# A transformer layer on eight cores: first chunk of x and weights of k loaded ahead, 18 identity products, ten homes for probabilities, and another order of events

## The chip, the cores and the metric

One Trainium2 chip with eight NeuronCores on two dies (cores 0 to 3 and 4 to 7). All eight run the same program, each for its own 256 of the 2048 rows, with no exchange between them. The metric is the device time of the slowest core, in microseconds (us); lower is better.

## The reference

One layer over x of shape (1, 2048, 128) in fp32, with attention and a mixture of experts side by side on the same normalised input:

```python
xn = _layernorm(x, axis=-1)
x = x + attn(xn, Wq, Wk, Wv, Wo) + ffn(xn, gate_w, gate_b, sw1, sb1, sw2, sb2, w1, b1, w2, b2)

# attention: 16 heads of 64, 4 heads of k and v, causal
scores = jnp.einsum('bhqd,bhkd->bhqk', q, k) * scale + causal
out = jnp.einsum('bhqk,bhkd->bhqd', softmax(scores), v)   # then @ Wo.T
# ffn: one shared expert and 8 routed ones, the top 2 of the gate's softmax
h = gelu(jnp.einsum('td,edf->etf', t, w1) + b1[:, None, :])
y = jnp.einsum('etf,efd->etd', h, w2) + b2[:, None, :]
routed = jnp.einsum('te,etd->td', combine, y)             # plus the shared expert
```

## The kernel before

Each core takes every eighth row of x as its queries (xo, two tiles of 128 rows) and all of x as keys and values, in four chunks of 512 rows. It normalises both, transposes them on TensorE, and makes q, k and v. Attention runs in four groups: two pairs of kv heads by two halves of the queries. For each group the kernel first finds the maximum of each row of scores by a plain pass over the keys (M), turns the maxima into a row (R), and then makes the scores anew, with the maximum taken off, in 36 steps over all groups (S: scores, on TensorE; the exponential of them, on ScalarE; P: probabilities times v, on TensorE; B: the sum of probabilities, on GpSimd in the first three groups and on VectorE in the last). q and k are split into a high part (fp32r, copied by ScalarE) and a low part (made by VectorE or GpSimd: I for q, J for k).

There is no scheduler at run time. A text named ORDER lists events, and every engine's program walks the same list and issues its own share of each event. What an engine does is thus in the order of the list, and semaphores couple the engines. The letters: L statistics of a part of x, H and Z factors and normalising (Z1 on VectorE, Z2 and Z3 on GpSimd), X transposes (X-1 is xo, X0 to X3 the chunks), Q, K, V the projections (`Q0.2`: pair 0, part 2; `K1.0`: pair 1, chunk 0), W a copy of the mask, G and T the gate, F and Y the two products of the experts, C the transposes of the gate's weights, A the causal mask on probabilities, D the sum over keys, N its reciprocal, O the output product. `M2.0.4.1` is group 2, head 0 of the pair, query block 4, key chunk 1. PSUM banks are dealt out along the list as well: an event waits until the last user of its bank has been read.

A probability tile has one of nine homes, taken in turn: six in pT, and, once they are free, wq_sb, w1's tile and chunks 2 and 3 of x_sb. A step whose home is in use waits for the P and the B of that earlier step.

Input comes by one queue (SyncE): xo, chunk 0 of x, pair 0 of Wq, wkvg (Wk, Wv and the gate together), chunk 1, masks, w1, chunks 2 and 3, and the rest. VectorE normalises xo first. Until the first transposes TensorE runs 13 products of the identity with itself:

```python
pe.wait_ge(consts, 9)
for _ in range(WARM):
    mm(all_banks[7][:, 0:P], ident[:, :], ident[:, :], start=True, stop=True)
for e in ORDER:
    kind = e[0]

    for past in BEFORE.get(e, []):
        if kind != "P" or past[0] != "P":
            pe.wait_ge(*freed(past))
```

Of the kernel before, what the change touches and what calls it, by code (L numbers as in the profile page):

```python
# [36 lines left out]
NP = 9  # L37

WARM = 13
# [70 lines left out]
def events(text):  # L110
# [26 lines left out]
assert [e[1:] for e in KINDS["X"]] == [(c,) for c in range(-1, NC)]  # L137
# [76 lines left out]
def layer(nc, xo, x, wq, wkvg, w1b1, w2, b2, wo, masks, out):  # L214
# [4 lines left out]
    with ctx:  # L219
# [26 lines left out]
        junk = x_sb[:, NO:NO + CH, :].rearrange("p t d -> p (t d)")  # L246
# [44 lines left out]
        wkvg_in, w1_in, w2_in, wo_in, masks_in = map(sem, ("wkvg_in", "w1_in", "w2_in", "wo_in", "masks_in"))  # L291
# [84 lines left out]
        def _(sp):  # L376
# [141 lines left out]
        def _(act):  # L518
# [10 lines left out]
            for e in ORDER:  # L529
# [101 lines left out]
        def _(dve):  # L631
# [6 lines left out]
            def own_and_first_statistics():  # L638

                tiles, now = LNPARTS[0], LNPARTS[1]  # L640
# [15 lines left out]
                spread(now.start)
# [466 lines left out]
```

## Time and profile before

| | |
|---|---|
| median of 2 runs | 147.08 us (146.96 to 147.19) |
| profiled execution | 146.96 us |
| its span on the slowest core, from the first instruction to the last | 145.1 us (143.7 to 145.1 over the cores) |
| TensorE, share of the span with a product in flight | 95% |
| VectorE, ScalarE, GpSimd busy | 76%, 53%, 48% |

The profile is of the profiled execution on its slowest core, core 0. Products on TensorE are pipelined and their ends are modelled, so a busy share near 100% means that products follow each other, not that the array is at its peak. Times in the views count from the start of the span.

### The profile page before, as it was taken

What the parts mean: (1) busy time and instruction counts of PE and PEld (TensorE: products, weight loads), DVE (VectorE), ACT (ScalarE), POOL (GpSimd) and SP (SyncE); (2) the same over time, 40 slices, a digit from 0 to 9 for tenths busy, and PEclk for the clock granted to TensorE, in tenths of its full rate; (3) what the DMA queues carried; (4) which work ended last, traced back from release to release, by engine and by line L of the source; (5) the groups of instructions that cost most, each with busy time, mean ns of one, the idle gap of its engine ahead of it and who ended that gap; (6) DMA issues with size and microseconds to landing.
All of it is one profiled execution on the core that took longest, in us unless ns stands there. A gap on an engine that the chain in (4) does not pass through costs nothing.

```text
span 145.1 us, 2349 instructions; the slowest of 8 cores (143.7 to 145.1 us)
## 1 busy us (share of the span) xinstructions
PE 137.9 (95%) x752; PEld 94.7 (65%) x752; DVE 110.2 (76%) x274; ACT 76.3 (53%) x114; POOL 69.4 (48%) x64
## 2 busy tenths in 40 slices
PE   4989899999899999999999999999999999999983
PEld 4954778768748467665578548487775585875352
DVE  1579899969991889998479778988473598999641
ACT  4047789997577702260578525646452057564030
POOL 3000007079979997207980089999669960000000
PEclk9999999999999999999999999999999999999998
DMA  3799821074003030000003000030000000000000
GB/s 41 197 289 324 262 65 46 0 185 107 0 5 72 0 72 0 7 0 2 0 0 72 0 5 0 0 72 0 0 5 0 0 0 5 0 18 0 2 0 18
DMA packets 3757, 6.78 MB, mean 47 GB/s; under 512 B 665, under 2 KB 1314, under 8 KB 3746
## 3 DMA queue, kind: packets, MB, share of 16 engines
q1 hardware_dynamic: 3746, 6.64, 17.6%
q8 instruction: 6, 0.10, 0.3%
q14 instruction: 5, 0.04, 0.1%
HBM read 3.85 MB, written 0.13 MB: 27 GB/s over the span
## 4 chain that ended last, share of the span: by engine, by line
PE 75%; DVE 15%; DMA 5%; issue 1%; SPq 1%; ACT 0%; DVEq 0%
PE od L1043 20%; PE st L1030 10%; PE st L1031 10%; DVE part L812 8%; PE free L975 6%; DMA x_sb<-in_x 5%; PE free L1052 3%; PE od L1069 3%; DVE x_sb L816 2%; PE od L975 2%; PE free L1005 2%; PE free L960 2%; PE free L987 2%; PE od L952 2%; PE free L952 2%
## 5 line engine op out<-in xcount | busy, mean ns | idle before, releaser
L514 POOL TENSOR_TENSOR acc<-acc,pT 128x1024 f32<-128x1024 f32 (+7 forms) x20 | 34.1, 1708 | 10.4 <-PE od L1043 7.6
L615 ACT ACTIVATE pT<-st 128x1024 f32<-128x1024 f32 (+1 forms) x23 | 22.2, 970 | 26.5 <-PE st L1031 24.6
L1030 PE MATMUL st<-q_hh,k_hl 128*128 128x512 f32 (+4 forms) x96 | 33.2, 351 | 0.0
L1031 PE MATMUL st<-q_lm,k_h 65*128 65x512 f32 (+4 forms) x96 | 30.3, 342 | 0.0
L812 DVE TENSOR_REDUCE part<-free 128x1 f32<-128x512 f32 (+1 forms) x33 | 21.3, 676 | 3.7 <-PE free L975 3.6
L1030 PEld LDWEIGHTS st<-q_hh,k_hl 128*128 128x128 f32 x96 | 18.2, 190 | 5.2 <-issue 2.7
L1043 PE MATMUL od<-pT,v_sb 128*64 128x512 f32 (+7 forms) x128 | 21.4, 460 | 0.0
L975 PE MATMUL free<-k_hl,q_hh 128*128 128x512 f32 (+1 forms) x52 | 20.8, 434 | 0.3 <-ACT v_sb L587 0.2
L1031 PEld LDWEIGHTS st<-q_lm,k_h 65*128 65x128 f32 x96 | 18.2, 189 | 2.3 <-issue 0.2
L865 DVE TENSOR_TENSOR acc<-acc,pT 128x1024 f32<-128x1024 f32 (+6 forms) x11 | 11.2, 1017 | 4.4 <-PE od L1043 3.9
L1043 PEld LDWEIGHTS od<-pT,v_sb 128*64 128x64 f32 x128 | 8.0, 136 | 9.3 <-issue 7.6
L816 DVE CUSTOM_DVE_ANT_0 x_sb<-free,all_masks 128x256 f32<-128x256 f32 (+1 forms) x19 | 10.2, 537 | 3.2 <-PE free L975 1.8
L975 PEld LDWEIGHTS free<-k_hl,q_hh 128*128 128x128 f32 x52 | 9.4, 189 | 4.8 <-DVE part L812 1.9
L491 POOL TENSOR_TENSOR q_lm<-whole,q_hh 64x512 fp32r<-64x512 f32 x2 | 2.5, 1274 | 20.2 <-ACT whole L524 20.1
L812 DVE TENSOR_REDUCE part<-od 128x1 f32<-128x512 f32 x16 | 10.9, 684 | 0.5 <-PE od L975 0.4
L975 PE MATMUL od<-k_hl,q_hh 128*128 128x512 f32 (+1 forms) x21 | 9.4, 447 | 0.2
L514 POOL TENSOR_TENSOR acc<-acc,x_sb 128x1024 f32<-128x1024 f32 (+2 forms) x3 | 4.9, 1636 | 8.3 <-PE od L1043 8.1
L907 PE MATMUL free<-ident 128*128 128x128 f32 x26 | 5.8, 421 | 2.2 <-POOL ident L432 2.2
L636 DVE BATCH_NORM_STATS2 stats<-x_sb 128x6 f32<-128x128 f32 x18 | 4.0, 279 | 5.0 <-DMA x_sb<-in_xo 3.0
L873 DVE TENSOR_TENSOR minus<-free,guess 128x512 f32<-128x512 f32 (+1 forms) x5 | 2.8, 583 | 6.5 <-ACT guess L627 6.5
L907 PEld LDWEIGHTS free<-ident 128*128 128x128 f32 x26 | 5.6, 330 | 2.2 <-POOL ident L432 2.2
L438 POOL TENSOR_SCALAR x_sb<-x_sb,mv,rstd 128x128 f32<-128x128 f32 x8 | 6.7, 845 | 0.2 <-POOL q_lm L491 0.2
(187 smaller groups left out, 249.3 us busy)
## 6 DMA issues: line engine op xcount, KB each, us to landing
k_h<-k_hl SPq DMA_DIRECT2D x16, 128.0 KB, 2.3
x_sb<-in_x SPq DMA_DIRECT2D x4, 256.0 KB, 9.0
w_sb<-in_w1b SPq DMA_DIRECT2D x1, 580.5 KB, 9.7
w_sb<-in_w SPq DMA_DIRECT2D x1, 576.0 KB
wq_sb<-in_wq SPq DMA_DIRECT2D x2, 256.0 KB, 7.7
wo_sb<-in_wo SPq DMA_DIRECT2D x1, 512.0 KB, 11.2
q_hh<-q_hh SPq DMA_DIRECT2D x2, 256.0 KB, 3.4
wkvg_sb<-in_wkvg SPq DMA_DIRECT2D x1, 264.0 KB, 7.0
```

Of the source, the lines that this page charges most:

```text
L438: last = pool.tensor_scalar(x_sb[:, t, :], x_sb[:, t, :], mv[:, t, 0:1], rstd[:, t:t + 1], ALU.subtract, ALU.mult)
L514: pool.tensor_tensor(total, total, probs(u)[:, :, at:at + w], ALU.add).then_inc(pool_added, 1)
L615: nc.scalar.activation(probs(u)[:, :, lo:], st[u % 2][:, :, lo:], ACT.Exp, scale=SCALE).then_inc(exp_ready, 1)
L812: nc.vector.reduce_max(dst, bank(e)[:, 0:w], AX.X).then_inc(pre_used, 1)
L816: nc.vector.tensor_tensor_reduce(out=junk[:, 0:w], in0=bank(e)[:, 0:w], in1=score_mask[:, 2 * MK - w:], scale=1.0, scalar=NEG, op0=ALU.add ...
L865: nc.vector.tensor_tensor(total, total, probs(u)[:, :, at:at + w], ALU.add).then_inc(dve_added, 1)
L907: mm(all_banks[7][:, 0:P], ident[:, :], ident[:, :], start=True, stop=True)
L952: mm(bank(e), wk_sb[:, P * p:P * p + P], xnT[:, W * c:W * c + W], start=True, stop=True).then_inc(k_done, 1)
L975: last = mm(bank(e)[:, 0:w], q_hh[:, 2 * p + eo, P * b:P * b + P], k_hl[:, 2 * p + eo, W * k:W * k + w], start=True, stop=not by_pe)
L1030: mm(dst, k_hl[:, kv, keys], q_hh[:, kv, cols], start=True, stop=False)
L1031: last = mm(dst, k_h1[:, kv, keys], q_lm[:, kv, cols], start=False, stop=True)
L1043: last = mm(od[g % 2][HD * eo:HD * eo + HD, lo:W], v_sb[:, kt, HD * kv:HD * kv + HD], probs(u)[:, eo, at:at + w], start=u in FIRST, stop=u ...
```

## The change

Seven things are done at once.

- Chunk 0 of x is loaded ahead of xo, and VectorE's first function is rewritten: statistics and factors of chunk 0 first, xo's steps placed between them, chunk 0 normalised before xo. X0 stands ahead of X-1.
- wkvg is loaded in two transfers: Wk ahead of Wq, Wv and the gate behind it, with a semaphore each.
- 18 identity products instead of 13.
- Ten homes for probabilities instead of nine: chunks 0 and 1 of x_sb become a home.
- The scrap output of the masked maxima, which lay in chunk 0 of x_sb, lies in `minus`.
- The waits on transposed chunks are counted by place in the list, since X0 is now first.
- ORDER is another list of the same events (243 of TensorE's in both).

```diff
-NP = 9
-
-WARM = 13
+NP = 10
+
+WARM = 18
...
-    L0 L1 X-1 L2 Q0.0 X0 H0 I0.0 H1 H2 Q0.1 K0.0 Q0.2 H3 H4 W Q0.3 Z1 J0.0 X1 I0.1 G M0.0.0.0 M0.1.0.0 M0.0.1.0
...
+    L0 L1 L2 X0 X-1 W H0 K0.0 H1 H2 Q0.0 H3 H4 Q0.1 Q0.2 Z1 I0.0 J0.0 Q0.3 X1 I0.1 I0.2 F0 M0.0.0.0 M0.1.0.0
...
-        junk = x_sb[:, NO:NO + CH, :].rearrange("p t d -> p (t d)")
...
+        junk = minus
...
-            if n < NP - 3:
+            if n < NP - 4:
                 return pT[:, n]
-            if n == NP - 1:
-                return x_sb[:, NO + 2 * CH:XT, :].rearrange("p (e t) d -> p e (t d)", e=2)
-            return wq_sb[:, :, :] if n == NP - 3 else w1_pad[:, 0:2 * W].rearrange("p (e c) -> p e c", e=2)
+            if n >= NP - 2:
+                at = NO + 2 * CH * (n - NP + 2)
+                return x_sb[:, at:at + 2 * CH, :].rearrange("p (e t) d -> p e (t d)", e=2)
+            return wq_sb[:, :, :] if n == NP - 4 else w1_pad[:, 0:2 * W].rearrange("p (e c) -> p e c", e=2)
...
+            load_x(0)
             sp.dma_start(x_sb[:, 0:NO, :], xo.rearrange("(t p) d -> p t d", p=P)).then_inc(x_in[0], 16)
-            load_x(0)
+            sp.dma_start(wk_sb, wkvg[:, 0:KV * HD]).then_inc(wk_in, 16)
             sp.dma_start(wq_sb[:, 0, :], wq[:, 0, :]).then_inc(wq_in[0], 16)
-            sp.dma_start(wkvg_sb[:, :], wkvg).then_inc(wkvg_in, 16)
+            sp.dma_start(wkvg_sb[:, KV * HD:], wkvg[:, KV * HD:]).then_inc(wvg_in, 16)
             load_x(1)
```

VectorE's new first function, in place of `own_and_first_statistics` and two calls of `normalise`:

```python
def first_and_own():

    now, own = LNPARTS[1], LNPARTS[0]
    dve.wait_ge(x_in[1], 16)
    for t in range(now.start, now.stop):
        last = spread(t)
    last.then_inc(ln_step, 1)
    dve.wait_ge(ln_step, 1)
    for t in range(now.start, now.stop):
        last = nc.vector.bn_aggr(mv[:, t, :], stats[:, t, :])
    last.then_inc(ln_step, 1)
    ...
    dve.wait_ge(x_in[0], 16)
    for t in range(NO):
        last = spread(t)
    last.then_inc(own_step, 1)
    dve.wait_ge(std_ready, 1)
    nc.vector.reciprocal(r0[:, now], std[:, now]).then_inc(ln_step, 1)
    ...
    dve.wait_ge(ln_step, 7)
    normalised(NO, x_sb[:, NO, :])
    dve.wait_ge(own_step, 4)
    nc.vector.tensor_tensor(r1[:, own], r0[:, own], r0[:, own], ALU.mult).then_inc(own_step, 1)
    ...
    normalised(NO + 3, x_sb[:, NO + 3, :]).then_inc(xn_ready, 1)
    dve.wait_ge(own_step, 7)
    for t in range(NO):
        last = normalised(t, xno[:, t, :])
    last.then_inc(xn_ready, 1)
```

TensorE at the start of the program, before. `ident` is the identity, the rows on `xno` and `x_sb` are the transposes X-1, X0 and X1, those on `xnoT,wq_sb` the products Q0.0 to Q0.3, that on `xnT,wkvg_sb` K0.0, that on `wkvg_sb,xnoT` the gate G, and `k_hl,q_hh` the first of the maxima.

```order
L907 MATMUL free<-ident 128x128 x13
L920 MATMUL st<-ident,xno 128x128 x2
L933 MATMUL st<-xnoT,wq_sb 64x256 x4
L920 MATMUL st<-ident,x_sb 128x128 x4
L933 MATMUL st<-xnoT,wq_sb 64x256 x4
L952 MATMUL od<-xnT,wkvg_sb 128x512
L933 MATMUL od<-xnoT,wq_sb 64x256 x4
L933 MATMUL free<-xnoT,wq_sb 64x256 x4
L920 MATMUL free<-ident,x_sb 128x128 x4
L939 MATMUL st<-wkvg_sb,xnoT 128x8 x2
L975 MATMUL st<-k_hl,q_hh 128x256
```

The same engine and place now; `xnoT,w_sb` is the first product of the experts, F0.

```order
L920 MATMUL free<-ident 128x128 x18
L933 MATMUL st<-ident,x_sb 128x128 x4
L933 MATMUL st<-ident,xno 128x128 x2
L965 MATMUL st<-xnT,wkvg_sb 128x512
L946 MATMUL st<-xnoT,wq_sb 64x256 x4
L946 MATMUL od<-xnoT,wq_sb 64x256 x8
L946 MATMUL free<-xnoT,wq_sb 64x256 x4
L933 MATMUL free<-ident,x_sb 128x128 x4
L959 MATMUL st<-xnoT,w_sb 128x256 x2
L988 MATMUL st<-k_hl,q_hh 128x256
```

X0 and K0.0 moved ahead of all four products of q, which now stand in a row; F0 moved ahead of the first maximum, and the gate behind it.

GpSimd between the factors of chunks 2 and 3 (`rstd`) and its first sum of probabilities (`acc`), before. `q_lm<-on` is the low part of Q1.1, and the eight rows on `x_sb` normalise chunks 2 and 3.

```order
L465 TENSOR_SCALAR r<-rstd 128x8
L467 TENSOR_TENSOR rstd<-r 128x8
L491 TENSOR_TENSOR q_lm<-on,q_hh 64x2x16x16 x2
L438 TENSOR_SCALAR x_sb<-x_sb,mv,rstd 128x128 x8
L514 TENSOR_TENSOR acc<-acc,pT 128x2x448
```

And now:

```order
L467 TENSOR_SCALAR r<-rstd 128x8
L469 TENSOR_TENSOR rstd<-r 128x8
L440 TENSOR_SCALAR x_sb<-x_sb,mv,rstd 128x128 x8
L493 TENSOR_TENSOR q_lm<-on,q_hh 64x2x16x16 x2
L516 TENSOR_TENSOR acc<-acc,pT 128x2x448
```

The normalising of chunks 2 and 3 moved ahead of the low part of Q1.1.

ScalarE around the rows of maxima of group 0 (`q_lm<-free 1x512`), before. `k_hl<-od 64x512 x2` is the copy of K1.0, and the second one that of K1.1; `v_sb` are copies of v.

```order
L587 ACTIVATE v_sb<-st 128x512
L560 ACTIVATE q_hh<-st 64x2x16x16 x2
L524 ACTIVATE on<-st 128x512
L594 ACTIVATE q_lm<-free 1x512
L594 ACTIVATE q_lm<-st 1x512
L581 ACTIVATE k_hl<-od 64x512 x2
L587 ACTIVATE v_sb<-free 128x512
L587 ACTIVATE v_sb<-st 128x512
L581 ACTIVATE k_hl<-od 64x512 x2
```

And now:

```order
L562 ACTIVATE q_hh<-free 64x2x16x16 x2
L526 ACTIVATE on<-free 128x512
L583 ACTIVATE k_hl<-od 64x512 x2
L589 ACTIVATE v_sb<-st 128x512
L596 ACTIVATE q_lm<-st 1x512 x2
L589 ACTIVATE v_sb<-st 128x512
L589 ACTIVATE v_sb<-free 128x512
L583 ACTIVATE k_hl<-od 64x512 x2
```

The copy of K1.0 moved ahead of the rows of maxima, and the first copy of v behind it.

## Rows read from the trace of the kernel before

**Rows 1.** Spans and granted clock of the cores, the slowest and the fastest.

```profile
core 0: 145.1 us, clock 0.997
...
core 3: 143.7 us, clock 0.997
```

**Rows 2.** The page: shares of the span of the chain that ended last.

```profile
PE 75%; DVE 15%; DMA 5%; issue 1%; SPq 1%; ACT 0%; DVEq 0%
```

**Rows 3.** The chain at its start: start, length (us), what.

```profile
2.19 0.43 SPq L384
2.67 7.64 DMA x_sb<-in_x
...
15.80 0.36 PE st L975
```

**Rows 4.** TensorE's timeline, 2 to 16 us: start, length, line, operation, shapes, idle before.

```profile
2.16 5.79 PE L907 MATMUL free<-ident 128*128 128x128 f32 x26 [2.16 <-POOL ident L432]
...
9.66 0.66 PE L920 MATMUL st<-ident,x_sb 128*128 128x128 f32 x4
...
11.26 1.12 PE L952 MATMUL od<-xnT,wkvg_sb 128*128 128x512 f32 x2
12.31 1.08 PE L933 MATMUL od<-xnoT,wq_sb 128*64 128x256 f32 x8
13.23 1.03 PE L933 MATMUL free<-xnoT,wq_sb 128*64 128x256 f32 x8
14.29 0.66 PE L920 MATMUL free<-ident,x_sb 128*128 128x128 f32 x4
14.78 0.51 PE L939 MATMUL st<-wkvg_sb,xnoT 128*128 128x8 f32 x4
```

**Rows 5.** VectorE's timeline at the start: xo, then chunk 0 of x.

```profile
3.00 0.49 DVE L636 BATCH_NORM_STATS2 stats<-x_sb 128x6 f32<-128x128 f32 x2 [3.00 <-DMA x_sb<-in_xo]
...
5.76 0.29 DVE L636 BATCH_NORM_STATS2 stats<-x_sb 128x6 f32<-128x128 f32 x1 [1.27 <-DMA x_sb<-in_x]
...
8.47 1.12 DVE L705 TENSOR_SCALAR x_sb<-x_sb,mv,rstd 128x128 f32<-128x128 f32 x4
```

**Rows 6.** Timelines of VectorE, GpSimd and TensorE, 30 to 40 us.

```profile
30.26 1.39 DVE L797 TENSOR_TENSOR k_hl<-od,k_hl 64x512 fp32r<-64x512 f32 x2 [0.79 <-ACT k_hl L581]
...
32.86 2.65 POOL L491 TENSOR_TENSOR q_lm<-on,q_hh 64x512 fp32r<-64x512 f32 x2
35.69 6.68 POOL L438 TENSOR_SCALAR x_sb<-x_sb,mv,rstd 128x128 f32<-128x128 f32 x8 [0.18 <-POOL q_lm L491]
...
39.12 0.63 PE L920 MATMUL od<-ident,x_sb 128*128 128x128 f32 x4 [0.58 <-DVE part L812]
```

**Rows 7.** The chain in the maxima of group 2.

```profile
53.33 5.47 DVE part L812 x9
```

**Rows 8.** VectorE's mask steps (L852), its idle slots near 50 us, and GpSimd's sum there.

```profile
35.76 0.29 DVE L852 TENSOR_TENSOR acc<-acc,all_masks 128x128 f32<-128x128 f32 x1
...
49.11 0.69 DVE L812 TENSOR_REDUCE part<-od 128x1 f32<-128x512 f32 x1 [0.40 <-PE od L975]
49.72 1.24 DVE L852 TENSOR_TENSOR acc<-acc,all_masks 128x128 f32<-128x128 f32 x1
51.42 1.29 DVE L812 TENSOR_REDUCE part<-free 128x1 f32<-128x512 f32 x2 [0.46 <-PE free L975]
...
49.00 2.62 POOL L514 TENSOR_TENSOR acc<-acc,pT 128x768 f32<-128x768 f32 x2
```

**Rows 9.** Busy time from 69.4 us on; GpSimd's last sum of group 2; its denominators.

```profile
69.40:140.00 70.60, 70.55 (x389) 45.93 (x387) 53.15 (x100) 35.05 (x45) 36.08 (x20) 1.00 0.04 9
...
116.52 2.06 POOL L514 TENSOR_TENSOR acc<-acc,pT 128x512 f32<-128x512 f32 x1 [0.17 <-POOL acc L514]
...
120.47 0.86 PE free L1052 x4
```

More of the change, by code:

```diff
@@ L136 @@
 assert ORDER.index(("O", PAIRS - 1)) < ORDER.index(("Y", 0)) < ORDER.index(("Y", 4)) < ORDER.index(("O", PAIRS))
-assert [e[1:] for e in KINDS["X"]] == [(c,) for c in range(-1, NC)]
+assert [e[1] for e in KINDS["X"]] == [0, -1, 1, 2, 3]
 assert [e[1] for e in KINDS["B"]] == SUMMED
@@ L636, in spread, with normalised @@
                 return nc.vector.bn_stats(stats[:, t, :], x_sb[:, t, :])
-            def own_and_first_statistics():
-                tiles, now = LNPARTS[0], LNPARTS[1]
+            def normalised(t, to):
+                return nc.vector.tensor_scalar(to, x_sb[:, t, :], mv[:, t, 0:1], rstd[:, t:t + 1], ALU.subtract, ALU.mult)
+            def first_and_own():
+                now, own = LNPARTS[1], LNPARTS[0]
+                dve.wait_ge(x_in[1], 16)
+                for t in range(now.start, now.stop):
+                    last = spread(t)
+                last.then_inc(ln_step, 1)
+                dve.wait_ge(ln_step, 1)
+                for t in range(now.start, now.stop):
+                    last = nc.vector.bn_aggr(mv[:, t, :], stats[:, t, :])
+                last.then_inc(ln_step, 1)
+                dve.wait_ge(ln_step, 2)
+                nc.vector.tensor_scalar(vare[:, now], mv[:, now, 1], EPS, -0.5, ALU.add, ALU.mult).then_inc(ln_step, 1)
                 dve.wait_ge(x_in[0], 16)
@@ L648, in own_and_first_statistics @@
                 last.then_inc(own_step, 1)
+                dve.wait_ge(ln_step, 4)
+                nc.vector.tensor_tensor(r1[:, now], r0[:, now], r0[:, now], ALU.mult).then_inc(ln_step, 1)
                 dve.wait_ge(own_step, 2)
-                nc.vector.tensor_scalar(vare[:, tiles], mv[:, tiles, 1], EPS, -0.5, ALU.add, ALU.mult).then_inc(own_step, 1)
-                dve.wait_ge(std_ready, 1)
-                nc.vector.reciprocal(r0[:, tiles], std[:, tiles]).then_inc(own_step, 1)
+                nc.vector.tensor_scalar(vare[:, own], mv[:, own, 1], EPS, -0.5, ALU.add, ALU.mult).then_inc(own_step, 1)
@@ new lines, in first_and_own @@
+                dve.wait_ge(ln_step, 5)
+                nc.vector.tensor_tensor(std[:, now], r1[:, now], vare[:, now], ALU.mult).then_inc(ln_step, 1)
+                dve.wait_ge(ln_step, 6)
+                nc.vector.scalar_tensor_tensor(out=rstd[:, now], in0=std[:, now], scalar=1.5, in1=r0[:, now],
+                                               op0=ALU.add, op1=ALU.mult).then_inc(ln_step, 1)
+                dve.wait_ge(std_ready, 2)
+                nc.vector.reciprocal(r0[:, own], std[:, own]).then_inc(own_step, 1)
@@ L659, in own_and_first_statistics @@
-                spread(now.start + 1)
+                nc.vector.tensor_tensor(std[:, own], r1[:, own], vare[:, own], ALU.mult).then_inc(own_step, 1)
+                normalised(NO + 2, x_sb[:, NO + 2, :])
                 dve.wait_ge(own_step, 6)
-                nc.vector.scalar_tensor_tensor(out=rstd[:, tiles], in0=std[:, tiles], scalar=1.5, in1=r0[:, tiles],
+                nc.vector.scalar_tensor_tensor(out=rstd[:, own], in0=std[:, own], scalar=1.5, in1=r0[:, own],
                                                op0=ALU.add, op1=ALU.mult).then_inc(own_step, 1)
-                spread(now.start + 2)
@@ L664, in own_and_first_statistics @@
-                spread(now.start + 3).then_inc(ln_step, 1)
-                dve.wait_ge(ln_step, 1)
-                for t in range(now.start, now.stop):
-                    last = nc.vector.bn_aggr(mv[:, t, :], stats[:, t, :])
-                last.then_inc(ln_step, 1)
+                normalised(NO + 3, x_sb[:, NO + 3, :]).then_inc(xn_ready, 1)
                 dve.wait_ge(own_step, 7)
+                for t in range(NO):
+                    last = normalised(t, xno[:, t, :])
+                last.then_inc(xn_ready, 1)
@@ L752, in _ @@
                     if k == 0:
-                        own_and_first_statistics()
-                        normalise(range(NO), xno)
+                        first_and_own()
                     if k > 1:
                         statistics(k)
-                    if k == 1:
-                        for n in range(5):
-                            factor_step(k, n)
-                        dve.wait_ge(ln_step, LN)
-                        normalise(chunk(0), x_sb[:, NO:NO + CH, :])
                 if kind == "H":
@@ L765, in _ @@
                     dve.wait_ge(ln_step, 2 * LN)
-                    normalise(chunk(1), x_sb[:, NO + CH:NO + 2 * CH, :])
+                    for t in chunk(1):
+                        last = normalised(t, x_sb[:, t, :])
+                    last.then_inc(xn_ready, 1)
                 if kind == "I" and origin(e) not in POOL_LOWS:
```

69 lines of the change are left out of this document (31 added, 38 removed).

## Prediction

> **What bounds the kernel now.** I read the spans of the cores first, then the chain of work that ended last, then engine timelines wherever that chain leaves TensorE. The profiled execution took 146.96 us, against a median of 147.08 for the two runs; its slowest core spans 145.1 us and the fastest 143.7 [rows 1], so 1.9 us lie outside the span and I make the sum against 146.96. Of the chain 75% is TensorE, 15% VectorE and 5% a DMA [rows 2]: this is a kernel held by TensorE with a few places where something else decides, and a resequencing can gain only there.
>
> First place: the start. The chain begins with the load of chunk 1 of x, which lands at 10.3, and goes through VectorE alone: statistics, factors, normalising, then the low half of k's chunk 0; the first product of the row maxima starts right behind it, at 15.80 [rows 3]. TensorE meanwhile runs identity products, transposes, four products of q and one of k, with gaps [rows 4]. Second place: the row maxima of group 1, 30 to 40 us. VectorE sits idle 0.79 us for ScalarE's copy of k (pair 1, chunk 0), and TensorE 0.58 us in front of the transposes of x's chunk 2 at 39.12 [rows 6]. Third place: the maxima of group 2. From 51.42 [rows 8] the chain is VectorE's reductions, nine of them in one piece of 5.47 [rows 7]. From 69.4 to 140 TensorE is busy 70.55 of 70.60 us [rows 9].
>
> **The start, part by part.** x's chunk 0 now goes first in the queue and xo second; the bytes ahead of chunk 1 are the same (256+128+256+264 KB), as wkvg is only cut in two. One more DMA is issued ahead of it, which holds the queue for 0.43, but it landed 7.64 us after its issue [rows 3], so it waits for bytes and not for its issue. I leave its landing at 10.3, with 0 to +0.5 for the extra issue. A gain has a bound too: the slowest core could do as well as the fastest, 1.4 us shorter [rows 1].
>
> How early does chunk 0 land? The first transfer landed at 3.00 with half the bytes; chunk 0 as the second at 5.76 [rows 5]. Bounds are thus 3.0 and 5.76; I take 4.4, between them. From landing to the end of normalising it took 3.83 us (5.76 to 8.47+1.12 [rows 5]). Now xo's steps stand between, where before they had run during the wait for chunk 0: two statistics (0.49), an aggregation and four small steps, of which most fall into waits for a semaphore. I add 0.7: normalised at 4.4+4.5 = 8.9.
>
> The five added identity products are ten rows on TensorE. 26 rows took 5.79 us, 0.21 apart, where the same 128-column rows of the transposes stand 0.11 apart (four in 0.66 with the tail of the last) [rows 4]: the identities run at the lower of the two clock levels, 1.2 GHz, nearly to their end. At the higher level the ten cost 1.1, at the lower 2.1; they would end at 9.0 or 10.0. I take 9.0, since the rows behind them ran at the higher level. That is where chunk 0 is ready as well, so they hide the wait and cost nothing; if chunk 0 lands at 3.4 they cost about 1 us of head start.
>
> From 9.0 the line through TensorE is: transposes and ScalarE's copy until the product of k, 1.6 in the trace (9.66 to 11.26), 1.4 if no product of q is in between; k's product 1.05; four products of q, 0.92 each (12.31 to 13.23), 3.7; the transposes of chunk 1, 0.5; the first FFN product, as many columns as one of q without its pairing, 0.9 [rows 4]. Sum 9.0+1.4+1.05+3.7+0.5+0.9 = 16.55, against 15.80 before. But at that point the FFN product is done, and the gate's product (14.78 to about 15.3, 0.5) is not: credit 0.4. VectorE's own line, from 10.3, is the same work with one low half of q now behind the normalising rather than in the wait for ScalarE's root, some 0.2 that the wait hid: by VectorE the maxima could start at 16.0. So TensorE, not VectorE, is late next. Net **+0.35 us**, with bounds from -0.2 (chunk 0 early: VectorE's 16.0 decides and the credit counts) to +1.4 (chunk 0 lands at 5.3: 0.9 more on the line, and the 0.1 to 0.2 of each copy no longer hidden).
>
> ScalarE's mask copy (W) now stands ahead of the root for chunk 1 and waits for the masks, which are queued behind chunk 1. The root is wanted only after chunk 1's statistics and aggregation; the masks have that long to land, and I price it at nothing.
>
> **The middle.** ScalarE copies k (pair 1, chunk 0) before the rows of maxima and a copy of v, not behind them; VectorE's wait of 0.79 goes. GpSimd normalises chunks 2 and 3 before the low half of q, which took 2.65, so chunk 2 is ready at about 36.4 instead of 39.0 (half of the 6.68 from 35.69) [rows 6]. The transposes of chunk 2 now ask for the bank of an earlier maximum: the wait of 0.58 goes or shrinks. What is late next is VectorE, whose reductions fill this stretch. The two waits lie in sequence on the chain, so the bound is 0.79+0.58 = 1.37; I take **-1.1**, and 0 as the other end, if the reductions simply close up behind them.
>
> In group 2 both orders give TensorE the same set of work before the rows of maxima R2.0, and VectorE the same reductions except that one mask step (A4, 0.29 for its shape when GpSimd does not add [rows 8]) moves behind the second reduction. There the trace has idle slots of 0.40 and 0.46, the second ahead of 51.42 [rows 8], which hide it: 0, with up to +0.4. The same slots, closed up, would give -0.86.
>
> A mask step of 128x128 took 0.29 in one place and 1.24 in another, at 49.72, where GpSimd was adding from 49.00 on [rows 8]. The Trainium skill, page "GPSIMD Engine Reference", section "1. Specifications", says that GpSimd's SBUF interfaces are shared with VectorE and contended by VectorE instructions with two SBUF inputs. By that rule A4, which now stands nearer to GpSimd's additions, is as long as the one at 49.72. This agrees with the two rows.
>
> The tenth home for probabilities lets an exponential be written one step earlier. Where the ring of homes goes round, TensorE is full already [rows 9]: 0. The denominators of group 2 now stand ahead of the last product of that place instead of behind it, 1.0 us earlier; GpSimd's last sum ended at 118.58 and they started at 120.47 [rows 9]: slack 1.9, so 0, with up to +0.5.
>
> Sum: 146.96 + 0.35 - 1.1 = **146.2 us**.
>
> **Rivals.** (a) TensorE's start becomes the bound: chunk 0 lands late, at 5.3 (its old 5.76 less one issue), all its steps and then k and four products of q follow in a line, and nothing is gained later, since the group 2 reductions close up. 146.96+1.4 = 148.4. It decides from a landing of about 4.9, where the loss at the start outweighs 1.1 in the middle. For it: its landing before was 2.8 us behind xo's for twice the bytes. Against: the queue is empty now.
>
> (b) Nothing moves: the start is held by chunk 1 of x and the middle by VectorE's reductions, whatever stands around them: 147.0. For it speaks that both sets are equal at R2.0.
>
> (c) The VectorE stretches loosen too: the start's -0.2, all of 1.37 and the 0.86 before 51.42 add up to -2.4, 144.5. It takes three bounds at once; to pass 144.1, chunk 1 would have to land 0.5 earlier on the slowest core as well, out of the 1.4 between the cores.
>
> (d) A4 takes 1.24 as the step at 49.72 did. That is 0.95 more than 0.29; 0.4 to 0.9 of it fits the idle slots, so the loss is at most 0.5: 146.7.
>
> **How the numbers follow.** Forecast 0.48 (145.4 to 146.8), (b) 0.2, (a) 0.17, (d) 0.08, (c) 0.07. A change under 2%, 2.9 us, can hardly be told from none here. Below 144.1 only (c) with an earlier chunk 1 reaches: faster 0.05. Slower than 150.0 needs more than the price of (a): 0.03. The range runs from 144.5, where (c) ends, to 148.2, short of the end of (a).
>
> **What the profile after would show.** Right: chunk 0 normalised at about 9; TensorE's rows without a gap from there to the first maximum at about 16.5; no 0.79 of ScalarE's k copy ahead of VectorE's low half near 30; the transposes of chunk 2 without a wait; VectorE still on the chain in group 2's maxima. Wrong: chunk 0's statistics beginning after 5; identities still running when chunk 0 is ready; the chain showing GpSimd's sums ahead of the denominators near 118; or a wait for chunk 1 that moved with the extra DMA.

## The result, and the profile after

| | before | after |
|---|---|---|
| median (executions) | 147.03 us (9: 146.90 to 147.70) | 146.17 us (4: 145.96 to 146.24) |
| ratio | | 0.9931, 95% interval 0.9906 to 0.9956 |
| profiled execution | 146.96 us | 146.23 us |
| its longest span | 145.1 us, core 0 | 144.3 us, core 6 |

Eight of twelve executions of the changed kernel took about 166 us, with two or four cores at a granted clock of 0.82 to 0.83, and one of ten of the kernel before took 150.38; they are left out here and in every comparison below.

The gain is about 1 us, real and under 2%. Spans of the cores after, the fastest and the slowest, against [rows 1]; then the shares of the chain, against [rows 2]:

```profile
core 3: 143.0 us, clock 0.997
...
core 6: 144.3 us, clock 1.000
```

```profile
PE 78%; DVE 12%; DMA 5%; SPq 1%; issue 1%; ACT 0%; DVEq 0%
```

VectorE lost three points of the chain to TensorE. The beginning of the chain after (start, length, what), against [rows 3]:

```profile
2.61 0.43 SPq L386
3.09 7.60 DMA x_sb<-in_x
10.72 0.89 DVE stats L638 x4
```

It still begins with chunk 1, now issued at 3.09 and landed at 10.69. TensorE's timeline of the same core, against [rows 4], with the gate behind the first maxima:

```profile
2.16 5.95 PE L920 MATMUL free<-ident 128*128 128x128 f32 x36 [2.16 <-POOL ident L434]
7.94 0.60 PE L933 MATMUL st<-ident,x_sb 128*128 128x128 f32 x4
...
9.23 1.13 PE L965 MATMUL st<-xnT,wkvg_sb 128*128 128x512 f32 x2 [0.47 <-ACT xnT L551]
10.28 1.08 PE L946 MATMUL st<-xnoT,wq_sb 128*64 128x256 f32 x8
...
14.35 0.66 PE L933 MATMUL free<-ident,x_sb 128*128 128x128 f32 x4 [0.40 <-DVE x_sb L641]
14.85 1.03 PE L959 MATMUL st<-xnoT,w_sb 128*128 128x256 f32 x4
16.46 0.36 PE L988 MATMUL st<-k_hl,q_hh 128*128 128x256 f32 x1 [0.58 <-DVE k_hl L810]
...
19.43 0.51 PE L952 MATMUL st<-wkvg_sb,xnoT 128*128 128x8 f32 x4
```

The first maximum starts at 16.46 instead of 15.80, with two waits for VectorE ahead of it. VectorE's timeline, against [rows 5]:

```profile
3.77 0.87 DVE L638 BATCH_NORM_STATS2 stats<-x_sb 128x6 f32<-128x128 f32 x4 [3.77 <-DMA x_sb<-in_x]
...
7.42 0.34 DVE L641 TENSOR_SCALAR x_sb<-x_sb,mv,rstd 128x128 f32<-128x128 f32 x1
...
10.72 0.87 DVE L638 BATCH_NORM_STATS2 stats<-x_sb 128x6 f32<-128x128 f32 x4 [2.45 <-DMA x_sb<-in_x]
```

Chunk 0 is there at 3.75 and normalised at 7.76. Then VectorE waits 2.45 for chunk 1. The stretch of [rows 6] after, VectorE, GpSimd and TensorE, with VectorE's first reduction of group 1 (32.21) and its last (42.48):

```profile
29.61 1.39 DVE L810 TENSOR_TENSOR k_hl<-od,k_hl 64x512 fp32r<-64x512 f32 x2
...
32.21 0.42 DVE L829 CUSTOM_DVE_ANT_0 minus<-free,all_masks 128x256 f32<-128x256 f32 x1 [0.94 <-PE free L988]
...
39.13 0.42 DVE L865 TENSOR_TENSOR pT<-pT,all_masks 128x256 f32<-128x256 f32 x1
...
42.48 0.17 DVE L834 TENSOR_REDUCE gmx<-part 128x4 f32<-128x16 f32 x1
...
32.82 6.26 POOL L440 TENSOR_SCALAR x_sb<-x_sb,mv,rstd 128x128 f32<-128x128 f32 x8 [0.17 <-POOL rstd L469]
39.31 2.73 POOL L493 TENSOR_TENSOR q_lm<-on,q_hh 64x512 fp32r<-64x512 f32 x2 [0.24 <-POOL x_sb L440]
...
38.33 0.60 PE L933 MATMUL free<-ident,x_sb 128*128 128x128 f32 x4
```

The wait of 0.79 and that of 0.58 are gone. The chain in group 2, against [rows 7], and the mask steps and idle slots there, against [rows 8]:

```profile
52.84 5.47 DVE part L825 x9
```

```profile
47.44 0.28 DVE L865 TENSOR_TENSOR pT<-pT,all_masks 128x128 f32<-128x128 f32 x1
48.39 0.69 DVE L825 TENSOR_REDUCE part<-free 128x1 f32<-128x512 f32 x1 [0.67 <-PE free L988]
...
49.60 0.60 DVE L865 TENSOR_TENSOR acc<-acc,all_masks 128x128 f32<-128x128 f32 x1
50.94 1.29 DVE L825 TENSOR_REDUCE part<-free 128x1 f32<-128x512 f32 x2 [0.74 <-PE free L988]
```

The nine reductions are as long as before; A4 is the row at 47.44. The rest, against [rows 9]:

```profile
69.40:139.20 69.80, 69.80 (x383) 45.42 (x383) 52.75 (x99) 34.97 (x44) 35.29 (x20) 1.00 0.04 9
...
115.69 2.06 POOL L516 TENSOR_TENSOR acc<-acc,x_sb 128x512 f32<-128x512 f32 x1 [0.17 <-POOL acc L516]
...
118.77 1.08 PE L1065 MATMUL free<-acc,ones 128*64 128x512 f32 x4
```

TensorE is full, and GpSimd's last sum of group 2 ends 1.0 ahead of the denominators.

**Where the microsecond came from.** Cut the span at the first maximum. Up to there the slowest core lost 0.66 (16.46 against 15.80). From there to the end the cores took 129.17 to 129.66 before and 127.76 to 127.91 after: 129.26 against 127.85 on the two profiled cores, 1.41 less. Of this, about 0.43 is put down to a swap, by the length of the rows alone, as no run moves them back: the first FFN product (four products of 128x256, 0.87) is done ahead of the cut now, and the gate (four rows, most of them 0.11 apart, up to 0.44) behind it. Corrected for that, the start cost about 0.23 and the rest gave about 1.0.

### The profile page after: what moved, and what is told of

The parts are those of the page before. It is cut to its first block, busy times and chain, and to the rows that moved or that the text cites. A ratio compares the mean times of both kernels' runs of the same rounds, so it can differ in the third digit from the quotient of the medians.

```text
span 144.3 us, 2369 instructions; the slowest of 8 cores (143.0 to 144.3 us)
## 1 busy us (share of the span) xinstructions
PE 137.3 (95%) x762; PEld 94.7 (66%) x762; DVE 110.9 (77%) x274; ACT 76.3 (53%) x114; POOL 69.0 (48%) x64
## 4 chain that ended last, share of the span: by engine, by line
PE 78%; DVE 12%; DMA 5%; SPq 1%; issue 1%; ACT 0%; DVEq 0%
PE od L1056 20%; PE st L1044 11%; PE st L1043 11%; DVE part L825 7%; PE free L988 6%; DMA x_sb<-in_x 5%; PE free L965 3%; PE free L1018 3%; PE od L988 3%; PE free L1065 3%; PE od L1082 3%; PE free L973 2%; PE free L1000 2%; DVE minus L829 2%; PE od L973 1%; PE st L988 1%
## 5 line engine op out<-in xcount | busy, mean ns | idle before, releaser
L516 POOL TENSOR_TENSOR acc<-acc,pT 128x1024 f32<-128x1024 f32 (+7 forms) x17 | 28.6, 1681 | 11.0 <-PE od L1056 7.5
L617 ACT ACTIVATE pT<-st 128x1024 f32<-128x1024 f32 (+1 forms) x20 | 19.4, 980 | 25.2 <-PE st L1044 25.0
L825 DVE TENSOR_REDUCE part<-free 128x1 f32<-128x512 f32 x30 | 19.7, 683 | 2.4 <-PE free L988 2.3
L1056 PE MATMUL od<-pT,v_sb 128*64 128x512 f32 (+7 forms) x104 | 19.0, 486 | 0.0
L516 POOL TENSOR_TENSOR acc<-acc,x_sb 128x1024 f32<-128x1024 f32 (+3 forms) x5 | 10.5, 2094 | 8.6 <-PE od L1056 8.1
L878 DVE TENSOR_TENSOR acc<-acc,pT 128x1024 f32<-128x1024 f32 (+2 forms) x8 | 9.8, 1230 | 4.2 <-PE od L1056 3.2
L1056 PEld LDWEIGHTS od<-pT,v_sb 128*64 128x64 f32 x104 | 6.4, 136 | 8.5 <-issue 6.7
L829 DVE CUSTOM_DVE_ANT_0 minus<-free,all_masks 128x256 f32<-128x256 f32 (+1 forms) x17 | 9.3, 549 | 3.2 <-PE free L988 1.8
L988 PE MATMUL od<-k_hl,q_hh 128*128 128x512 f32 (+1 forms) x25 | 11.5, 460 | 0.0
L596 ACT ACTIVATE q_lm<-free 1x512 fp32r<-1x512 f32 x5 | 2.8, 584 | 8.9 <-PE free L1000 8.9
```

The source lines that it names most:

```text
L516: pool.tensor_tensor(total, total, probs(u)[:, :, at:at + w], ALU.add).then_inc(pool_added, 1)
L617: nc.scalar.activation(probs(u)[:, :, lo:], st[u % 2][:, :, lo:], ACT.Exp, scale=SCALE).then_inc(exp_ready, 1)
L825: nc.vector.reduce_max(dst, bank(e)[:, 0:w], AX.X).then_inc(pre_used, 1)
L829: nc.vector.tensor_tensor_reduce(out=junk[:, 0:w], in0=bank(e)[:, 0:w], in1=score_mask[:, 2 * MK - w:], scale=1.0, scalar=NEG, op0=ALU.add ...
L878: nc.vector.tensor_tensor(total, total, probs(u)[:, :, at:at + w], ALU.add).then_inc(dve_added, 1)
L988: last = mm(bank(e)[:, 0:w], q_hh[:, 2 * p + eo, P * b:P * b + P], k_hl[:, 2 * p + eo, W * k:W * k + w], start=True, stop=not by_pe)
```

## The experiments

Times are medians; the ratio, with its 95% interval, is to the kernel before, timed with them on the same chip (146.9 to 147.1).

**Chunk 1 ahead of Wv and the gate.**

```diff
             sp.dma_start(wq_sb[:, 0, :], wq[:, 0, :]).then_inc(wq_in[0], 16)
-            sp.dma_start(wkvg_sb[:, KV * HD:], wkvg[:, KV * HD:]).then_inc(wvg_in, 16)
             load_x(1)
+            sp.dma_start(wkvg_sb[:, KV * HD:], wkvg[:, KV * HD:]).then_inc(wvg_in, 16)
```

> The changed kernel with the load of chunk 1 of x issued ahead of the load of Wv and the gate (136 KB less and one issue less in front of it). Theory one, the start is held by chunk 1's landing and VectorE's line behind it (5.77 us from landing to the first maximum): chunk 1 lands 0.7 to 1.2 earlier, the first maximum starts earlier until TensorE's own line of products is the bound, which has 0.4 and 0.58 idle in the changed kernel; 145.2 (0.989 of the kernel before). Rival, TensorE's line of k and four products of q holds the start: the first maximum stays at about 16.4 on the slowest core; 146.0 (0.993).

Measured 146.01, ratio 0.9929 (0.9916 to 0.9941): no change, the rival's time. Chunk 1 did land 1.0 earlier (9.06 against 10.06, means of eight cores; 0.6 if all profiles are taken: 9.24 over the four with this order of loads, 9.84 over the five with the changed kernel's). Core 3, the slowest, TensorE and then VectorE and ScalarE:

```profile
2.16 7.08 PE L920 MATMUL free<-ident 128*128 128x128 f32 x36 [2.16 <-POOL ident L434]
9.08 0.60 PE L933 MATMUL st<-ident,x_sb 128*128 128x128 f32 x4
...
16.20 0.47 PE L988 MATMUL st<-k_hl,q_hh 128*128 128x256 f32 x1
...
11.91 0.18 DVE L717 RECIPROCAL r<-std 128x4 f32<-128x4 f32 x1 [0.87 <-ACT std L538]
...
11.27 0.42 ACT L535 ACTIVATE k_hl<-all_masks 128x256 fp32r<-128x256 f32 x1 [0.68 <-DMA all_masks<-in_masks]
```

The same 36 identity rows took 5.95 on core 6 above and 7.08 here, and chunk 0, normalised at 7.88, waited for them. ScalarE's root waits behind the mask copy as well. So the start has two ends, and which is later changes from core to core. In the changed kernel all eight cores obey one rule, with X0 as the start of the transposes of chunk 0: first maximum = the later of X0 + 7.12 and chunk 1's landing + 5.76.

| core | X0 | chunk 1 landed | later of the two | first maximum |
|---|---|---|---|---|
| 0 | 8.97 | 9.82 | 16.09 (X0) | 16.09 |
| 1 | 8.37 | 9.94 | 15.70 | 15.70 |
| 2 | 8.92 | 10.61 | 16.37 | 16.37 |
| 3 | 7.89 | 9.44 | 15.20 | 15.20 |
| 4 | 8.71 | 9.79 | 15.83 (X0) | 15.84 |
| 5 | 8.01 | 10.63 | 16.39 | 16.39 |
| 6 | 7.94 | 10.69 | 16.45 | 16.46 |
| 7 | 8.20 | 9.57 | 15.33 | 15.33 |

**Wk, Wv and the gate in one transfer again, in Wk's place.**

```diff
-            sp.dma_start(wk_sb, wkvg[:, 0:KV * HD]).then_inc(wk_in, 16)
+            sp.dma_start(wkvg_sb[:, :], wkvg).then_inc(wk_in, 16)
             sp.dma_start(wq_sb[:, 0, :], wq[:, 0, :]).then_inc(wq_in[0], 16)
-            sp.dma_start(wkvg_sb[:, KV * HD:], wkvg[:, KV * HD:]).then_inc(wvg_in, 16)
```

> The changed kernel with Wk, Wv and the gate in one transfer again, in the place of Wk. Theory one, the extra transfer ahead of chunk 1 costs its issue (0.43 to 0.47): chunk 1 lands about 0.5 earlier in the mean over cores (9.55 as in the kernel before, against 10.06), and the time is 145.6 (0.990). Rival, as the prediction had it, chunk 1 waits for bytes: it lands as in the changed kernel and the time stays 146.0 (0.993).

146.03, 0.9921 (0.9904 to 0.9939): no change again. Chunk 1 landed at 9.44 in the mean (8.35 to 10.04), 0.6 earlier with one issue less (one profile, against 9.66 to 10.06 in the five with the changed kernel's order), but cores 1, 2 and 7 started at X0 + 7.12 (15.64 to 15.72), and core 4 at its late landing of 10.04 plus 5.76.

**13 identity products.** `WARM = 18` becomes `WARM = 13`.

> The changed kernel with 13 identity products again instead of 18. In the profile of the changed kernel the first maximum started either 5.76 us after the landing of chunk 1 (six cores) or 7.12 us after the first transpose of chunk 0 (cores 0 and 4, whose identities ran at the lower clock level until 8.6 to 8.9 and so outlasted the normalising at 7.3 to 7.8). Theory (two ends at the start, and chunk 1 is the later one on the slowest core): the transposes of chunk 0 start at 7.4 to 8.0 on every core, but the slowest core is still held by a landing near 10.7, so 145.9 to 146.1, no change. Rival 1 (the identities hold the start): 145.4 to 145.6. Rival 2 (the five products had raised the clock for the work behind them): the first transposes and the product of k run at the lower level, about 0.7 to 1.5 more, 146.6 to 147.4.

The time, 146.48, is of a single execution and decides nothing. The profile of cores 0 to 5 shows the step: X0 at 7.50 to 7.91 instead of 7.89 to 8.97, and all six start at chunk 1's landing plus 5.75 to 5.86. The identity end is gone, the chunk 1 end stays; the first products did not slow down.

**Chunk 1 first, and the mask copy moved.** ScalarE copies the mask behind the root of chunk 1.

```diff
-    L0 L1 L2 X0 X-1 W H0 K0.0 H1 H2 Q0.0 H3 H4 Q0.1 Q0.2
+    L0 L1 L2 X0 X-1 H0 K0.0 H1 H2 Q0.0 H3 H4 W Q0.1 Q0.2
```

> The changed kernel with chunk 1 of x loaded ahead of Wv and the gate, and ScalarE's copy of the mask moved behind the root of chunk 1 and the first copy of q. With chunk 1 ahead alone, the cores whose identities ended at 8.7 to 9.0 started the first maximum at 15.9 to 16.2, and ScalarE's root waited for the masks on the others. Theory (the identities are the other end): the slowest core still starts at 16.0 to 16.2, so 145.8 to 146.0, although the root no longer waits. Rival (the wait for the masks held it): the first maximum comes 0.5 to 0.7 earlier, 145.3 to 145.5.

145.92, 0.9919 (0.9897 to 0.9941): the theory's time, and its mechanism. The root no longer waits (VectorE is idle 0.16 there), and seven of the eight cores start at X0 + 7.12. But the latest start, 8.61 + 7.12 = 15.73, is the rival's figure and not the 16.0 to 16.2 that I had written: the identities of this profile, whose time of 145.51 is the lowest of the six, ended earlier.

**The same with 13 identity products.**

> The same with 13 identity products instead of 18, so that all three ends of the start are moved. Theory (chunk 1, the masks and the identities each hold the start where the others don't): the transposes of chunk 0 start at 7.4 to 8.0, the first maximum 7.1 us behind that or 5.6 us behind a landing of chunk 1 at 9.1 to 9.6, so at 15.0 to 15.2 against 16.4: 1.2 less, 144.8, and at most 145.3 if the first rows run at the lower clock level. Rival (the clock): with fewer identities the first products run at the lower level and give it all back, 146.0 or more.

145.95, 0.9919 (0.9891 to 0.9946), not the 144.8 expected. The first half of the theory holds: the first maxima start at 14.63 to 15.65, 0.8 earlier on the slowest core than in the changed kernel, and the longest span is 143.50 in the mean against 144.25. But the time outside the longest span was 2.07 to 2.80 in these four executions, against 1.74 to 1.96 for the changed kernel. The clock rival didn't show in the rows.

**The same with 15.**

> The changed kernel with chunk 1 ahead of Wv and the gate, the mask copy moved as before, and 15 identity products. With 18 of them the first transposes of chunk 0 waited for the identities on seven cores (7.8 to 8.6, normalised at 7.4 to 8.0); with 13 they did not, and the mean span of a core fell from 143.5 to 143.0, but the time outside the slowest span rose from 1.9 to 2.4. Theory (the start counts in the time): the longest span is 143.5 to 143.6 and the time 145.5. Rival (what fewer identities save is given back outside the span): 145.9.

145.50, 0.9901 (0.9879 to 0.9923), as the theory said and the lowest of all kernels here, from three executions. The longest span is 143.57 in the mean and 1.88 to 1.96 lies outside it. The mean span of a core is 143.07 (30 core spans) against 143.68 (78) for the changed kernel. The interval overlaps the changed kernel's, so in time the half microsecond between them is not settled. On core 5, the slowest, the 30 identity rows still end behind the normalising (8.72 against 7.47), and X0 at 8.56 is the end that counts. On core 4 it is the reverse, and TensorE waits for VectorE's normalising:

```profile
2.16 4.99 PE L919 MATMUL free<-ident 128*128 128x128 f32 x30 [2.16 <-POOL ident L433]
7.91 0.66 PE L932 MATMUL st<-ident,x_sb 128*128 128x128 f32 x4 [0.77 <-DVE x_sb L640]
```

**The middle: K1.0 back behind the rows of maxima.**

```diff
-    L3 Q1.1 K1.0 V0.0 R0.0 R0.1 T4 Z2
+    L3 Q1.1 V0.0 R0.0 R0.1 K1.0 T4 Z2
```

> The changed kernel with K1.0 behind the rows of maxima R0.0 and R0.1 and behind V0.0, as it stood before. Theory, the early copy of k is what shortened the stretch from the first maximum to P0 (26.15 before, 25.01 now): 0.4 to 0.8 of it comes back, 146.4 to 146.8 (0.996 to 0.998). Rival, the reductions close up behind any order and the gain came from elsewhere: 146.0 (0.993).

146.08, 0.9929 (0.9915 to 0.9943): no loss. VectorE of core 3, the copy's low half and the first reduction of group 1:

```profile
30.13 1.39 DVE L809 TENSOR_TENSOR k_hl<-st,k_hl 64x512 fp32r<-64x512 f32 x2 [0.55 <-ACT k_hl L582]
...
32.06 0.42 DVE L828 CUSTOM_DVE_ANT_0 minus<-free,all_masks 128x256 f32<-128x256 f32 x1 [0.27 <-PE free L987]
```

A wait of 0.55 for the copy is back, and the wait for TensorE behind it shrinks from 0.94 to 0.27. VectorE had time there.

**GpSimd's order back.**

```diff
-    T4 Z2 T5 ... T7 Z3 M1.1.0.0 ... S3.0 I1.1 M1.0.3.0
+    T4 T5 ... T7 M1.1.0.0 ... S3.0 I1.1 Z2 Z3 M1.0.3.0
```

> The changed kernel with GpSimd's normalising of chunks 2 and 3 behind the low part of Q1.1 again. Theory: the transposes of chunk 2, at 38.5 in the changed kernel, wait for GpSimd until about 39, and 0.4 to 0.6 comes back, 146.5 (0.996). Rival, the wait of 0.58 in the kernel before was for VectorE's reduction, as the profile has it, and GpSimd's order is worth nothing: 146.0 (0.993).

146.62, 0.9976 (0.9964 to 0.9989): +0.45. The wait ahead of the transposes of chunk 2 is back, for GpSimd:

```profile
39.51 0.63 PE L932 MATMUL free<-ident,x_sb 128*128 128x128 f32 x4 [0.45 <-POOL x_sb L439]
```

**That part alone, in the kernel before.** Z2 and Z3 stand ahead of I1.1 in the old list.

> The kernel before with one part of the new order alone: GpSimd normalises chunks 2 and 3 (Z2, Z3) ahead of the low half of q of pair 1 (I1.1). Theory (GpSimd's order is what frees the transposes of chunk 2): the wait of 0.58 in front of them goes, 146.4 to 146.6 against 147.05 for the kernel before. Rival (the place or the bank of the transposes does it, which the trace of before names with VectorE's reduction): the wait stays, 147.0.

146.90, 0.9995 (0.9980 to 1.0009): nothing gained, as the rival said, but not for its reason: the wait did go. VectorE, GpSimd and TensorE, core 0:

```profile
40.14 2.15 DVE L851 TENSOR_TENSOR pT<-pT,all_masks 128x256 f32<-128x256 f32 x2
...
39.31 2.70 POOL L490 TENSOR_TENSOR q_lm<-on,q_hh 64x512 fp32r<-64x512 f32 x2 [0.23 <-POOL x_sb L437]
...
38.47 0.66 PE L919 MATMUL od<-ident,x_sb 128*128 128x128 f32 x4
...
42.95 0.48 PE L959 MATMUL od<-wkvg_sb,xnT 128*128 128x256 f32 x1 [0.30 <-DVE part L815]
```

The transposes start at 38.47, but two mask steps of 0.42 each became 0.73 and 1.49 beside GpSimd's low half of q, and TensorE waits for VectorE later on.

**The mask steps moved, in the kernel before; and both.** A1 goes behind M1.1.3.0 and A2 behind R1.0; the second kernel also has Z2 and Z3 ahead of I1.1.

```diff
-    S3.1 M1.1.3.0 S4.0 M1.0.2.1 Z2 X2 M1.1.2.1 S4.1 A1 Z3 B1 C A2 M1.0.3.1 K0.2 M1.1.3.1 P0 V2.0 R1.0 R1.1
+    S3.1 M1.1.3.0 A1 S4.0 M1.0.2.1 Z2 X2 M1.1.2.1 S4.1 Z3 B1 C M1.0.3.1 K0.2 M1.1.3.1 P0 V2.0 R1.0 A2 R1.1
```

> The kernel before with VectorE's two mask steps A1 and A2 moved to the places that they have in the new order (A1 behind the reduction of M1.1.3.0, A2 behind R1.0), and GpSimd's order as it was. Theory (the two parts are worth something only together): VectorE is 0.3 shorter before P0, but the transposes of chunk 2 still wait for GpSimd until 39.1, so the stretch from the first maximum to the end stays within 0.2 of the 129.3 of before, 146.8 to 147.0. Rival (the mask steps alone are the gain of the new order): 146.4.

> The kernel before with both: Z2 and Z3 ahead of I1.1 on GpSimd, and A1 and A2 moved. With Z2 and Z3 alone the wait in front of the transposes of chunk 2 went (38.47 instead of 39.12), but A1 and A2 then stood beside GpSimd's low half of q and took 0.73 and 1.49 instead of 0.42 and 0.42, and V2.0 waited 0.30 for VectorE. Theory (that contention gave the gain back): A1 and A2 take 0.4 again, V2.0 doesn't wait, the stretch from the first maximum to the end is 0.5 to 0.7 shorter than before, 146.3 to 146.5. Rival (something later holds the group 2 maxima in any case): 146.9.

147.16, 1.0022 (1.0008 to 1.0036), and 146.92, 1.0011 (0.9979 to 1.0044). The first gained nothing, as expected, and is a little above its range. The second failed my theory: A1 and A2 take 0.42 again and V2.0 doesn't wait, yet nothing is gained. A later mask step beside GpSimd now takes 2.17, but VectorE is idle behind it.

What is left is VectorE's line through group 1: the time of its first and last reduction, and of the end, all counted from the first maximum of the program. I worked these out from the starts of the rows on each profile's slowest core. The column R1.0 is the start, on TensorE, of the two products (R1.0 and R1.1) that turn this group's maxima into rows.

| kernel | first reduction | end of the last | line | R1.0 | end of the span |
|---|---|---|---|---|---|
| before | 16.85 | 27.16 | 10.31 | 28.12 | 129.26 |
| after | 15.75 | 26.19 | 10.44 | 26.98 | 127.85 |
| after, K1.0 late | 15.71 | 26.14 | 10.43 | 26.97 | 127.87 |
| after, Z2 Z3 late | 15.64 | 26.50 | 10.86 | 27.31 | 128.20 |
| before, Z2 Z3 early | 16.85 | 28.28 | 11.43 | 28.22 | 129.43 |
| before, masks moved | 16.84 | 27.16 | 10.31 | 28.12 | 129.63 |
| before, both | 16.97 | 27.06 | 10.09 | 28.02 | 129.30 |
| after, V1.1 early (below) | 16.25 | 27.32 | 11.07 | 28.28 | 129.23 |

No edit that only removed waits inside the line moved the end. The changed kernel begins it 1.10 earlier.

The length of the line does not tell the price by itself. With Z2 and Z3 early in the kernel before it is 1.12 longer, and R1.0 comes only 0.10 and the end 0.17 later: the last reduction ended 0.96 ahead of R1.0 there, time that the longer line used up. R1.0 of before, of after and of that run:

```profile
43.92 1.04 PE L987 MATMUL free<-ident,gmx 128*65 128x128 f32 x8
```

```profile
43.45 1.04 PE L1000 MATMUL free<-ident,gmx 128*65 128x128 f32 x8
```

```profile
43.92 1.04 PE L986 MATMUL free<-ident,gmx 128*65 128x128 f32 x8
```

From R1.0 to the end all eight kernels take 100.9 to 101.5, so most of what parts them is there when TensorE begins R1.0: 1.14 of the 1.41.

**V1.1 back ahead of group 1.** In the changed list this product of v stands behind the first three maxima of group 1, in the old one ahead of them.

```diff
-    V1.0 K1.1 S0.0 M1.0.0.0 T7 Z3 M1.1.0.0 T8 S0.1 T9 S1.0 M1.0.1.0 S1.1 V1.1 J1.1
+    V1.0 K1.1 S0.0 V1.1 M1.0.0.0 T7 Z3 M1.1.0.0 T8 S0.1 T9 S1.0 M1.0.1.0 S1.1 J1.1
```

> The changed kernel with one product of v (V1.1, four rows, 0.87) moved back ahead of the first maximum of group 1 (M1.0.0.0), where the kernel before has it. In the traces VectorE's line of group 1's maxima takes 10.3 to 10.4 in both kernels, but begins 16.85 after the first maximum of all in the kernel before and 15.75 after it in the changed one. Theory (the start of that line is the gain): it begins 16.4 to 16.6 after the first maximum, and the stretch from there to the end grows from 127.85 by 0.6 to 0.85, 146.65 to 146.9. Rival (the sum of TensorE's work decides, wherever V1.1 stands): 127.85 stays, 146.05.

147.66, 1.0050 (1.0029 to 1.0072): 1.5 slower than the changed kernel, and slower than the kernel before. The theory's side, and about twice its size; the line begins at 16.25, less late than the 16.4 to 16.6 expected, and the rest comes from its length. VectorE's first reduction, two mask steps, GpSimd, and TensorE's waits for VectorE, core 3:

```profile
32.48 0.42 DVE L828 CUSTOM_DVE_ANT_0 minus<-od,all_masks 128x256 f32<-128x256 f32 x1 [1.44 <-PE od L987]
...
37.37 0.47 DVE L864 TENSOR_TENSOR acc<-acc,all_masks 128x128 f32<-128x128 f32 x1
...
39.56 1.06 DVE L864 TENSOR_TENSOR pT<-pT,all_masks 128x256 f32<-128x256 f32 x1
...
39.06 2.69 POOL L492 TENSOR_TENSOR q_lm<-on,q_hh 64x512 fp32r<-64x512 f32 x2 [0.23 <-POOL x_sb L439]
...
38.50 0.66 PE L932 MATMUL free<-ident,x_sb 128*128 128x128 f32 x4 [0.34 <-DVE part L824]
...
41.02 0.50 PE L987 MATMUL od<-k_hl,q_hh 128*128 128x512 f32 x1 [0.58 <-DVE part L828]
```

VectorE waits 1.44 instead of 0.94 for the first maximum of the group, the line begins 0.50 later, and so A1, at 39.13 just ahead of GpSimd's low half after the change, now falls into it and takes 1.06 instead of 0.42. TensorE's work is the same, but here it waits for that line, 0.34 ahead of the transposes of chunk 2 and 0.58 ahead of a maximum behind A1. So in the new order the place of V1.1 is worth more than the whole gain of the change: 0.50 through the start of VectorE's line, 0.63 through its length, as it collides with GpSimd, and 0.25 behind it. In the old order it was not moved alone.

## Why the prediction came out

The time, 146.2 forecast and 146.17 measured, is right; its two terms are right in size, one with the wrong bound in it, and the other for the wrong reason. That the sum came out to 0.03 is in part luck.

- **Chunk 0 early.** I took a landing of 4.4 and normalising at 8.9; the slowest core had 3.75 and 7.76, and all cores 3.32 to 3.94. Within the bounds, nearer to the lower one. The queue was empty, as I said against rival (a).
- **Five more identity products.** Forecast: done at 9.0, or 10.0 at the lower level, hiding the wait for chunk 0. X0 started at 7.89 to 8.97, up to 1.4 behind the normalising, and on cores 0 and 4 this is the end that counts. That cost was in the text as a condition, not in the sum.
- **TensorE's line to the first maximum.** 7.55 forecast from the end of the identities (1.4, 1.05, 3.7, 0.5 and 0.9), 7.12 measured.
- **"So TensorE, not VectorE, is late next".** This step failed on six cores, the slowest among them: VectorE is, since chunk 1's landing did not stay at 10.3. By core the mean went from 9.55 to 10.06, the +0.5 that I had as the end of its range. Over all profiles it is less, 9.53 (four with the old order of loads) to 9.84 (five with the new), but on the latest of the eight cores it landed at 9.70 to 10.30 in the four and at 10.35 to 11.37 in the five. I had argued that it waits for bytes and not for its issue; with one transfer less it came 0.6 earlier, in the one profile of it. On the sum the misses cancel: +0.35 forecast, 0.23 measured.
- **The mask copy at nothing.** Right for the changed kernel (ScalarE finishes it at 11.63 and waits for VectorE until 12.04), but only because chunk 1 is late: with chunk 1 earlier it cost VectorE a wait of 0.87.
- **The middle, -1.1.** Measured -1.0, and the reason failed. "The two waits lie in sequence on the chain, so the bound is 1.37": the 0.79 for K1.0's copy is worth nothing (146.08 with it back), and the 0.58 ahead of the transposes nothing by itself (146.90) and 0.45 inside the new order (146.62). In the same paragraph I wrote that VectorE's reductions fill the stretch; the price should have been read from that line's start, and from where TensorE waits for it, and not from every wait inside it. The line begins 1.10 earlier; less the swap of FFN and gate, which I booked at the start, that is 0.67, and 0.50 of it is the place of V1.1, as the run that moved it back shows, and I did not mention it. The line is 0.13 longer, and 0.44 is gained behind it: 0.17 up to R1.0, 0.22 in the maxima of group 2 and 0.05 later. What makes these no run tells.
- **Group 2, the tenth home and the denominators at nothing.** Right but for the 0.22 in group 2: 5.47 in both, TensorE full from 69.4 on, and 1.0 left between GpSimd's last sum and the denominators.
- **Rival (d), A4 at 1.24.** It took 0.28. It began 0.08 ahead of the end of a sum, in a gap. The mechanism behind it is there and decided elsewhere: it is 0.63 of what V1.1 cost, and when Z2 and Z3 moved alone it lengthened the line by 1.1, at almost no price.
- **The signs.** Two of my signs of being wrong were there: identities still running when chunk 0 was normalised, on seven of the eight cores, and a wait for chunk 1 that moved with the extra transfer. TensorE's rows without a gap, a sign of being right, were not: it waits 0.47, 0.40 and 0.58 before the first maximum.

## What to carry to other kernels

Where one engine's run of small steps fills a stretch, find when that run begins, and where the engine that bounds the kernel waits for one of its steps; a wait inside it that is removed can come back as the next wait, and a longer run can cost nothing. With a start that several transfers and engines share, list every end for every core: removing the latest shows the second, and here three moved together (chunk 1 first, mask copy later, 15 identities) shortened the spans, with the time not settled. Before a VectorE step with two inputs is moved, look at what GpSimd runs when it begins.

## What the runs showed of the hardware

**VectorE against GpSimd.** In the two profiled kernels, before and after, 92 mask steps (all cores) began inside a GpSimd instruction that combines two tensors, more than 0.1 from either end of it. Every one ended behind that instruction's end, by 0.28 (256 columns) or 0.15 (128), to within 0.01, however long that was: the step at 49.72 of [rows 8] runs to 50.96, and GpSimd's first sum there ends at 50.81. Beside GpSimd's normalising, with one tensor as input, they were held little or not: 0.41 to 0.50 for 256 columns. In the kernel before A1 and A2 ran beside it:

```profile
40.26 0.76 DVE L852 TENSOR_TENSOR pT<-pT,all_masks 128x256 f32<-128x256 f32 x2
```

The Trainium skill, page "SBUF — State Buffer", section "🔬 SBUF: two separate sides", calls the port pair that the two share an exclusive lock: whichever starts first has it for the whole instruction, a VectorE instruction with two SBUF inputs against a GpSimd one that reads SBUF. The 0.28 and 0.15 agree; the normalising, which reads SBUF too, hardly blocked, and there the measurement decides.

**The identities' rate differs between cores.** They begin at 2.16 on every core. Of the 35 steps from row to row in the changed kernel, 13 (core 5) to 26 (core 0) were 0.22 long, twice the 0.11 of the rest: the lower of the two clock levels, 1.2 GHz, by the spacing. The granted clock of the profile is 1.00 in that stretch, so only the spacing shows it. What sets it for a core no run shows; the end of the 36 rows moved between 7.8 and 9.1, and up to 9.4 in the variants with 18 identities.

**Time outside the span.** With 18 or 15 identities 1.74 to 1.96 us of the time lay outside the longest span; with 13, in the kernel before and its variants and in two of the changed kernel, 1.75 to 2.80. This took back most of what the 13 saved in the span. No run shows why.
